# Attention groups 1 and 2: one key piece before the two turned weights instead of after them

## What was changed

In groups 1 and 2 the first K piece moves ahead of the two T pieces. The second K piece keeps its place. As the pieces alternate between the side banks, the K piece takes the bank that the first T piece had, the first T piece the one that the second had, and the second T piece the one that the K piece had.

```diff
     pieces = {0: [("K", 0), ("V", 0), ("K", 1), ("V", 1), ("V", 2), ("V", 3), ("V", 4), ("V", 5)],
-              1: [("T", 0), ("T", 1), ("K", 0), ("K", 1)],
-              2: [("T", 2), ("T", 3), ("K", 0), ("K", 1)],
+              1: [("K", 0), ("T", 0), ("T", 1), ("K", 1)],
+              2: [("K", 0), ("T", 2), ("T", 3), ("K", 1)],
               3: [("K", 0), ("K", 1)]}[g]
     if last and g > 0:
         pieces = [p for p in pieces if p[0] != "K"]
```

## The program it belongs to

```python
def attention(q, k, v, ...):            # q is the layer norm of x; k and v are the context
    qh, kh, vh = (proj(q, wq, bq), proj(k, wk, bk), proj(v, wv, bv))
    scores = jnp.einsum('bhqd,bhkd->bhqk', qh, kh) / jnp.sqrt(jnp.float32(D_K))
    probs = jax.nn.softmax(scores, axis=-1)
    ctx = jnp.einsum('bhqk,bhkd->bhqd', probs, vh)
    return ctx.transpose(0, 2, 1, 3).reshape(B, S, D_MODEL) @ wo.T + bo
x = x + attention(_layernorm(x), ctx_1024, ctx_1024, ...)
x = x + ffn(_layernorm(x), ...)          # fp4_linear(silu(gate) * up, w_down)
```

## Where the time went without the edit

| | |
|---|---|
| time, median of 3 | 1200.46 us (1200.12 to 1202.37) |
| the profiled execution's own time | 1199.07 us |
| its span | 1197.0 us |
| mean granted TensorE clock | 0.962 |
| TensorE busy | 1073.8 us (90%) |
| VectorE busy | 862.2 us (72%) |
| ScalarE busy | 499.0 us (42%) |
| GpSimd busy | 516.6 us (43%) |
| TensorE at the turned weights (L1095), waiting for VectorE's `att` (L916), between 100 and 760 us | 39.5 us in 14 waits, longest 3.9 us |

### One profiled run, no edit

The page is one execution under the profiler, slowest core; times in us unless marked ns, Lnnn a source line. Parts: engine busy times, 40 slices in busy tenths (PEclk is TensorE's granted clock), DMA queues, the critical chain, the costliest instruction groups (busy, mean ns, idle before and its releaser), DMA issues. The chain is left out here.

```text
span 1197.0 us, 20865 instructions
## 1 busy us (share of the span) xinstructions
PE 1073.8 (90%) x7004; PEld 876.0 (73%) x7004; DVE 862.2 (72%) x1284; ACT 499.0 (42%) x932; POOL 516.6 (43%) x431
## 2 busy tenths in 40 slices
PE   6978899899899899899898999758999999999997
PEld 5876677677677677677776776446788888888885
DVE  7946688688787787787787787678765665666643
ACT  4433444543454444445534444444433333433321
POOL 4012555654664565546545556613332223233321
PEclk9988899999999999899999999869999999999998
DMA  8565254253353453453552434451111111112000
GB/s 273 177 192 151 72 141 127 73 162 106 83 155 100 106 155 91 130 131 96 146 152 71 129 96 108 168 202 41 57 45 45 44 44 44 53 53 70 28 18 26
DMA packets 84315, 124.45 MB, mean 104 GB/s; under 512 B 12336, under 2 KB 44080, under 8 KB 84272
## 3 DMA queue, kind: packets, MB, share of 16 engines
q1 hardware_dynamic: 84272, 123.88, 35.8%
HBM read 59.74 MB, written 27.00 MB: 72 GB/s over the span
## 5 line engine op out<-in xcount | busy, mean ns | idle before, releaser
L807 ACT ACTIVATE probs<-score_bank 125x448 f32<-125x448 f32 x384 | 203.4, 541 | 236.4 <-PE score_bank L1003 232.1
L860 DVE TENSOR_REDUCE mx<-max_banks 112x1 f32<-112x752 f32 x256 | 235.9, 935 | 68.4 <-PE max_banks L982 67.6
L1003 PE MATMUL score_bank<-qstack,kstack 98*125 98x224 f32 x768 | 155.4, 291 | 1.8 <-ACT probs L807 1.3
L982 PE MATMUL max_banks<-kstack,qstack 96*112 96x376 f32 x512 | 147.2, 370 | 7.1 <-DVE mx L860 4.1
L1003 PEld LDWEIGHTS score_bank<-qstack,kstack 98*125 98x125 f32 x768 | 135.5, 195 | 20.0 <-ACT probs L807 7.1
L76 PE MATMUL gu_banks<-w_hi,yT_hi 128*128 128x512 f32 (+1 forms) x336 | 126.5, 377 | 3.0 <-DVE raw_buf L1450 3.0
L732 POOL TENSOR_TENSOR half_sum<-probs 125x448 f32<-125x448 f32 x72 | 84.9, 1179 | 101.5 <-ACT probs L807 101.5
L78 PE MATMUL gu_banks<-w_hi,yT_lo 128*128 128x512 f32 (+1 forms) x336 | 125.4, 373 | 0.0
L982 PEld LDWEIGHTS max_banks<-kstack,qstack 96*112 96x112 f32 x512 | 77.8, 182 | 55.2 <-issue 39.8
L1120 PE MATMUL side_bank<-probs,v_sb 125*32 125x224 f32 x1536 | 99.3, 365 | 10.1 <-ACT v_sb L831 10.0
L736 POOL TENSOR_TENSOR half_sum<-half_sum,probs 125x448 f32<-125x448 f32 x72 | 83.7, 1163 | 47.1 <-ACT probs L807 41.1
(11 more groups left out here) (129 smaller groups left out, 2423.9 us busy)
## 6 DMA issues: line engine op xcount, KB each, us to landing
kstack<-kT_hi SPq DMA_DIRECT2D x256, 93.8 KB, 2.2
raw_buf<-ctxT SPq DMA_DIRECT2D x8, 1500.0 KB, 7.1
kstack<-kT_lo SPq DMA_DIRECT2D x128, 93.8 KB, 2.2
qstack<-q_s SPq DMA_DIRECT2D x96, 112.0 KB, 2.3
w_s<-w_T SPq DMA_DIRECT2D x33, 256.0 KB, 2.1
wt<-w_items SPq DMA_DIRECT2D x8, 1024.0 KB, 5.6
early_w<-w_s SPq DMA_DIRECT2D x4, 1024.0 KB, 7.2
late_lo<-w_s SPq DMA_DIRECT2D x5, 768.0 KB, 7.2
```

The costliest lines, as they stand in the source:

```text
L807: nc.scalar.activation(probs[:, h, 2 * cp * SQ:2 * (cp + 1) * SQ], score_banks[(HALF * h + cp) % 2][0:CH, 0:2 * SQ], ACT.Exp, scale=SCORE_ ...
L860: nc.vector.reduce_max(mx[:, 2 * h + t:2 * h + t + 1], max_banks[0:QT, t, :, 0:KH], AX.XY).then_inc(max_ready, 1)
L982: last = nc.tensor.matmul(max_banks[0:QT, t, s, 0:KH], qstack[0:96, g, h, t * QT:(t + 1) * QT], kstack[0:96, g, h, k0:k0 + KH], start=True ...
L1003: last = nc.tensor.matmul(score_banks[(HALF * h + cp) % 2][0:CH, k * SQ:(k + 1) * SQ], kstack[0:STACK, g, h, c * CH:(c + 1) * CH], qstack[ ...
```

## Measured

Run time went down by 2.7%.

The kernel after takes 1168.53 us (median of 4, 1165.40 to 1171.44), the kernel before in the same comparison 1200.29 us. The ratio is 0.9731 (95% interval 0.9695 to 0.9768): 31.8 us, or 2.7%, less. The profiled execution took 1165.4 us with a span of 1163.4 us. TensorE's busy time fell from 1073.8 to 1068.0 us and its share rose from 90% to 92%.

What follows compares the result with a forecast made beforehand. TensorE was taken to set the pace, apart from one stop in each of groups 1 and 2. From 1200.5 us, 30 for stops and 5 for the clock came off: 1165.5, predicted 1166 us, range 1156 to 1181.

Steps and rivals of the forecast that it cites:

- The main cause: Groups 1 and 2: TensorE's stops at the second turned weight for VectorE's normalising, 39.6 us over seven batches.
- Where the work goes in the meantime: Groups 1 and 2: the K piece takes the free side bank; its second quarter no longer waits for the normalising.
- The new wait: Second turned weight waits for VectorE's two maxima and K piece's low half: 1.2 us in group 1, about 0.6 in group 2.
- The idle term of group 1: Group 1: net gain of 2.9 us a batch against the old stop of 3.88 us, later pieces starting at once.
- The clock term: Group 1 ran at 0.93 granted, losing about 1.4 us; half counted as regained, 7 x 0.7 = 5 us.
- Group 2: Group 2: of the 1.78 us stop, a wait of about 0.6 us stays and 1.2 to 1.5 us are won.
- The way to slower: K piece and second turned weight wait for VectorE: 6.5 us new stops a batch against 5.66 removed, near 1206 us; slower 0.03.

## Review

### Why the prediction was right, and which terms were mis-sized

The forecast was 1166 us (1156 to 1181) with a chance of 0.94 for faster; 1168.53 us were measured, 0.9731 of before (0.9695 to 0.9768).

**The main cause was right, and is shown.** In groups 1 and 2 TensorE works through two key pieces (projections of keys) and two turned weights (transposed blocks of feed-forward weights), which alternate between two PSUM banks, the side banks. Before, the second turned weight went into the side bank that still held the last group's products, and TensorE stopped there until VectorE had normalised them: 39.5 us in 14 waits. After, that wait is 2.9 us. Keeping the old order of the pieces and only steering the second turned weight and the first key piece away from that bank gave 1162.8 us against 1200.8 us, all of the gain. Keeping the new order and putting the key piece into that bank gave 1244.5 us. It is the place at which the work meets the occupied bank, not the order of the work, that moved the time. With order and banks of before and only the normalising one maximum earlier on VectorE, the kernel took 1190.5 us and the wait fell from 39.5 to 25.6 us. That such a wait must be there follows from what the Trainium skill says ("PSUM — Partial Sum Buffer", section "PSUM bank collisions raise a hardware error"): the hardware does not arbitrate between TensorE and VectorE on one bank and the same 32 partitions of it, so software has to keep them apart. No run here let them meet.

**Where the work goes in the meantime: right.** The prediction let VectorE's own schedule stand (context halves of 3.49 us, then a maximum, then the normalising) and had TensorE do the key piece meanwhile. From the start of the context halves to the last step of the normalising it is 5.9 us before and 6.0 us after. That VectorE is late in group 1 because the context halves stand in front was read from these rows; no run moved them. One reading was wrong: the prediction says that the second quarter of the key piece no longer waits for the normalising, but before the change no quarter of a key piece in these groups waited for it. The 3.88 and 1.78 us stood at the second turned weight, as the prediction itself says at its start.

**The new wait: right in kind, too long in size.** The second turned weight was to wait for the key piece's low half behind two maxima. It does, in each of the 14 groups, for 0.77 us in group 1 and 0.33 us in group 2, where 1.2 and 0.6 us were said. In group 1 TensorE came 0.3 us later after the normalising than was estimated (306.84 against 304.95 us for the start of its last step), and VectorE was done with the low half 0.2 us sooner (at 307.55 us). The wait on a maximum (0.58 us) and the one left on the normalising (0.43 us) make 1.01 us, where 1.3 us were said.

**The idle term of group 1: mis-sized.** The prediction put 2.9 us a batch, although its own new waits (1.2 + 1.3 us) taken from 3.88 us leave 1.4 us; the rest was added on the word that later pieces would start at once. The idle time of group 1's period fell by 2.09 us, which is the old stop of 3.88 us less the three new ones of 1.78 us, and nothing beyond.

**The clock term: too small.** In group 1 before, the 4.13 us behind the stop ran at a granted clock of 0.59. The prediction took the loss as 1.4 us and counted half of it, 0.7 us. The busy time of the same 147 matmuls fell from 17.22 to 16.33 us, 0.89 us a batch, and the period of group 1 ran at 1.00. The errors of idle time and clock have opposite signs, but the second makes up only a small part of the first: 3.6 us a batch were said for group 1 and 2.98 us came.

**Group 2: slightly short.** 1.4 us a batch were said, 1.74 us came (1.52 idle, 0.22 busy). Over both groups that is 7 x 4.72 = 33.0 us by the trace, where 35 us were forecast; that the total came so close is in part luck, as this error is opposite to that of group 1's idle time. Of the 33.0 us some 25 are idle time and 8 are busy time. Some 6 of the 8 are group 1's, whose granted clock rose from 0.92 to 1.00; the 0.22 us a batch of group 2 are not clock, as it ran at 1.00 in both windows.

**The way to slower did not come.** The key piece starts earlier and so needs the context's low halves earlier, but no wait for them shows at it in the trace. The new waits are 1.78 us in group 1 and 0.33 us in group 2, where this way needed 6.5 us a batch. In the kernel with the new order in group 1 alone (1183.0 us) group 1 took 19.38 us, as in the full change, and group 2 its old 16.86 us: neither group pays for the other.

**Open:** two of the four executions of the kernel after took 1171.44 us and two about 1165.5 us. The profiled one belongs to the latter; what the others did longer was not seen.

### What to carry to other kernels

When two engines share a few banks in turn, ask of each piece which bank it falls into and when the slow reader of that bank will be done: a bank behind a busy engine should be touched last, and either a new order or a new assignment of banks does it. Price a stop of TensorE by the period of the stage and not by the stop alone: in the kernel with the key piece in the occupied bank and stops of 4.97 and 2.71 us the slow clock behind them cost more than the added idle time (4.16 against 2.77 us a batch). And take new waits off the old stop before a gain is written down; what is left over is the gain.

### What the runs showed of the hardware

- The clock behind a stop does not follow the stop's length alone. With the new order in group 1 alone, stops of 1.78 us left group 2 at a granted clock of 1.00 in one batch (16.86 us) and 0.91 in another (18.16 us) of one execution. With the old order and the normalising one maximum earlier, stops of 3.07 and 3.06 us in group 1 were followed by 2.81 and 5.50 us at about half clock, and the two costs took turns from batch to batch (22.51, 21.46, 22.36, 21.47, 22.37, 21.50, 22.39 us). Even in the kernel after, whose stops in group 1 were 1.26 us at its start and then 0.56, 0.43 and 0.76 us in that batch and much the same in the others, one group 1 of seven fell to 0.92:

```profile
546.74 0.66 PE L1095 MATMUL side_bank<-identity,wt 128*128 128x128 f32 x4 [0.43 <-DVE att L916]
...
548.95 1.00 PE L1095 MATMUL side_bank<-identity,wt 128*128 128x128 f32 x4 [0.76 <-DVE kT_lo L901]
...
551.08 0.51 PE L77 MATMUL side_bank<-ctx_lo,early_w 128*128 128x374 f32 x1
```

- Its window, the period of group 1 in that batch (us, busy of PE, PEld, DVE, ACT, POOL, clock, DMA):

```profile
533.75:554.67 20.92, 17.90 (x147) 13.65 (x145) 14.67 (x17) 11.63 (x22) 15.14 (x13) 0.92 0.37 102
```

- The Trainium skill ("TensorE: Matmul & The Clock Gate", section "What's actually happening") names two states of the gate, half rate and full rate, and says that its phase is not tied to the kernel, so that the number of slow matmuls changes from run to run. The rows fit this: matmuls of the key pieces last mostly 0.33 or 0.52 us, and equal stops had unequal costs.
